# A macaron block (feed-forward, state-space mixer, feed-forward): per-batch totals joined one step earlier, the last batch finished on VectorE, the head of a batch by halves of the channels

### What is the reference?

```python
# x: (4, 512, 128) float32; D_INNER 256, D_STATE 16, 8 experts with hidden size 512
def mixer(x):
    xb, z = split(x @ in_proj_w)
    xb = silu(causal_depthwise_conv(xb) + conv_b)
    dt_r, b, c = split(xb @ x_proj_w)              # 8, 16, 16 columns
    dt = softplus(dt_r @ dt_proj_w + dt_proj_b)
    a = -exp(A_log)
    # per channel d and state s, over time t:
    state = exp(dt * a) * state + dt * b * xb
    y = sum_s(state * c)
    return ((y + D_param * xb) * silu(z)) @ out_proj_w

def ffn(x):
    gate = x @ W_gate
    mask = softmax(where(gate >= second_largest(gate), gate, -inf))
    h = relu(einsum('bsd,edh->bseh', x, W1) + b1)
    y = einsum('bseh,ehd->bsed', h, W2) + b2
    return (y * mask[..., None]).mean(axis=-2)

x = x + 0.5 * ffn(layernorm(x))
x = x + mixer(layernorm(x))
x = x + 0.5 * ffn(layernorm(x))
```

### Which lines change?

The even total takes in the last state but one as before; then the totals are joined, once the odd total holds state 13, and the last state's product is added to the joined total in `u`. For the last batch this addition and the gating are done on VectorE by halves (`end0`, `end1`), not on GpSimd. The operations dt, dt*u and the first injection of a batch are issued by halves, each with a signal of its own. The normalisation negates the mean once and adds it, where it subtracted it. The sequences of steps of all engines are new.

```diff
--- before.py
+++ after.py
@@ -147,7 +147,9 @@
         ld_c = [sem(f"ld_c{q}") for q in range(NRING // 2)]
         m_dtproj, m_soft, m_dt, m_dtu = sem("m_dtproj"), sem("m_soft"), sem("m_dt"), sem("m_dtu")
         m_inject, m_sum = sem("m_inject"), sem("m_sum")
+        m_first = sem("m_first")
         m_even, m_odd, m_join = sem("m_even"), sem("m_odd"), sem("m_join")
+        m_end = [sem(f"m_end{h}") for h in range(NH)]
         m_decay, m_scan, m_read = ([sem(f"{name}{h}") for h in range(NH)] for name in ("m_decay", "m_scan", "m_read"))
         m_skip, m_y, m_outproj, m_epi = sem("m_skip"), sem("m_y"), sem("m_outproj"), sem("m_epi")
         stored = sem("stored")
@@ -166,32 +168,32 @@
             pe=dict(a="turn", b="vec", c="gate", d="mask", e="unit", f="tr", g="mturn", h="inproj", i="xproj", j="dtproj",
                     k="outproj"),
             dve=dict(a="w1_low", b="ln", c="xlow", d="route", e="weigh", f="scale", g="epi", h="mixer_weights", i="mln",
-                     j="m_xlo", k="conv", l="dt", m="dtu", n="scan0", o="read0", p="scan1", q="read1", r="mepi"))
+                     j="m_xlo", k="conv", l="dt", m="dtu", n="scan0", o="read0", p="scan1", q="read1", r="mepi", s="end0", t="end1"))
 
...
         def steps(engine):
@@ -231,6 +233,7 @@
             m, at = i // (S - 1), i % (S - 1)
             return S * m + at + (at > 0)
 
+        SUMS = 2
         EVENS, ODDS = (S - 2) // 2, (S - 4) // 2
 
         def added(n):
@@ -336,17 +339,18 @@
             nc.gpsimd.memset(xpad[:, :, :, 0:TAPS - 1], 0.0).then_inc(const_set, 1)
             pool.wait_ge(const_set, 2)
 
-            def normalise(src, mv, rstd, norm, ln, power, norm_free, normed, n):
+            def normalise(src, mv, rstd, norm, ln, power, norm_free, normed, n, frees=1):
                 pool.wait_ge(ln, 2 * n + 2)
                 nc.gpsimd.tensor_scalar(rstd[:, :], mv[:, :, 1], EPS, None, ALU.add).then_inc(power, 1)
+                nc.gpsimd.tensor_scalar(mv[:, :, 0], mv[:, :, 0], -1.0, None, ALU.mult)
                 pool.wait_ge(power, 2 * n + 1)
                 nc.gpsimd.tensor_tensor(rstd[:, :], rstd[:, :], neg_half[:, :], ALU.pow).then_inc(power, 1)
                 pool.wait_ge(power, 2 * n + 2)
                 if n > 0:
-                    pool.wait_ge(norm_free, n)
+                    pool.wait_ge(norm_free, frees * n)
                 for t in range(TT):
                     ins = nc.gpsimd.tensor_scalar(norm[:, t, :], src[:, t, :], mv[:, t, 0:1], rstd[:, t:t + 1],
-                                                  ALU.subtract, ALU.mult)
+                                                  ALU.add, ALU.mult)
                 ins.then_inc(normed, 1)
 
             for st, n in steps("pool"):
@@ -358,26 +362,32 @@
                 if st == "norm":
                     normalise(xres[:, n % B, :, :], f_mv, f_rstd, f_norm, f_ln, f_pow, f_gated, f_normed, n)
                 if st == "mnorm":
-                    normalise(xres[:, n, :, :], m_mv, m_rstd, m_norm, m_ln, m_pow, m_dt, m_normed, n)
+                    normalise(xres[:, n, :, :], m_mv, m_rstd, m_norm, m_ln, m_pow, m_dt, m_normed, n, NH)
                 if st == "inject":
                     m, pair = n // S, n // 2
                     if n >= NINJ:
                         pool.wait_ge(m_scan[0], n - NINJ + 1)
                         pool.wait_ge(m_scan[1], n - NINJ + 1)
-                    if n % S == 0:
-                        pool.wait_ge(m_dtu, m + 1)
                     if n % 2 == 0:
                         pool.wait_ge(ld_b[pair % (NRING // 2)], 16 * (pair // (NRING // 2)) + 16)
+                    if n % S == 0:
+                        for h in range(NH):
+                            pool.wait_ge(m_dtu, NH * m + h + 1)
+                            nc.gpsimd.tensor_tensor(inject[:, n % NINJ, h, :], dtu[:, m % 2, h, :], b_bc[:, n % NRING, :], ALU.mult)\
+                                .then_inc(m_first if h == 0 else m_inject, 1)
+                        continue
                     bcast = b_bc[:, n % NRING, :].unsqueeze(1).to_broadcast([P, NH, T])
                     nc.gpsimd.tensor_tensor(inject[:, n % NINJ, :, :], dtu[:, m % 2, :, :], bcast, ALU.mult).then_inc(m_inject, 1)
                 if st == "sum":
                     n = summed(n)
                     m, s_ = n // S, n % S
-                    total = u[:, m % 2, :, :] if s_ % 2 == 0 else y_odd[:, :, :]
+                    total = u[:, m % 2, :, :] if s_ % 2 == 0 or s_ == S - 1 else y_odd[:, :, :]
                     pool.wait_ge(m_read[0], n + 1)
                     pool.wait_ge(m_read[1], n + 1)
                     if s_ == 0:
                         pool.wait_ge(m_skip, m + 1)
+                    elif s_ == S - 1:
+                        pool.wait_ge(m_join, m + 1)
                     elif s_ != 3:
                         pool.wait_ge(*added(n - 2))
                     if s_ < S - 2:
@@ -387,10 +397,11 @@
                     else:
                         nc.gpsimd.tensor_tensor(total, total, read[:, n % NREAD, :, :], ALU.add).then_inc(m_sum, 1)
                 if st == "join":
-                    pool.wait_ge(m_sum, 2 * n + 2)
+                    pool.wait_ge(m_sum, SUMS * n + 1)
+                    pool.wait_ge(*added(S * n + S - 3))
                     nc.gpsimd.tensor_tensor(u[:, n % 2], u[:, n % 2], y_odd[:, :, :], ALU.add).then_inc(m_join, 1)
                 if st == "gather":
-                    pool.wait_ge(m_join, n + 1)
+                    pool.wait_ge(m_sum, SUMS * n + 2)
                     pool.wait_ge(m_gz, NH * (n + 1))
                     nc.gpsimd.tensor_tensor(zg[:, n % 2], u[:, n % 2], zg[:, n % 2], ALU.mult).then_inc(m_y, 1)
 
@@ -450,7 +461,7 @@
                         act.wait_ge(const_set, 2)
                         act.wait_ge(mix_prep, 1)
                     if m > 0:
-                        act.wait_ge(m_dt, m)
+                        act.wait_ge(m_dt, NH * m)
                     nc.scalar.activation(conv[:, h, :], xpad[:, m % 2, h, 0:T], ACT.Identity, scale=conv_sb[:, h, 0:1],
                                          bias=convb_sb[:, h:h + 1]).then_inc(m_tap0, 1)
                 if st == "silu_u":
@@ -479,14 +490,14 @@
                     act.wait_ge(m_soft, SOFTS * m + NH + h + 1)
                     nc.scalar.activation(dt_abs[:, h, :], dt_abs[:, h, :], ACT.Ln, bias=1.0).then_inc(m_soft, 1)
                 if st == "skip":
-                    act.wait_ge(m_dtu, n + 1)
+                    act.wait_ge(m_dtu, NH * (n + 1))
                     for h in range(NH):
                         ins = nc.scalar.activation(u[:, n % 2, h, :], u[:, n % 2, h, :], ACT.Copy, scale=dskip_sb[:, h:h + 1])
                     ins.then_inc(m_skip, 1)
                 if st in ("decay0", "decay1"):
                     h, m, s_ = int(st[-1]), n // S, n % S
                     if s_ == 0:
-                        act.wait_ge(m_dt, m + 1)
+                        act.wait_ge(m_dt, NH * m + h + 1)
                     if n > 0:
                         act.wait_ge(m_read[h], n)
                     nc.scalar.activation(d_ps[h][:, :], dt[:, m % 2, h, :], ACT.Exp,
@@ -606,7 +617,11 @@
                     nc.tensor.matmul(head_bank(st, n)[:, :], dtw_sb[2 * S:, h * P:(h + 1) * P], proj_sb[2 * S:, :],
                                      start=True, stop=True).then_inc(m_dtproj, 1)
                 if st == "outproj":
-                    pe.wait_ge(m_y, n + 1)
+                    if n < B - 1:
+                        pe.wait_ge(m_y, n + 1)
+                    else:
+                        for h in range(NH):
+                            pe.wait_ge(m_end[h], 2)
                     side_free(st, n)
                     for t in range(TT):
                         cols = slice(t * P, (t + 1) * P)
@@ -712,18 +727,23 @@
                                                    scalar=conv_sb[:, h, k:k + 1], in1=conv[:, h, :],
                                                    op0=ALU.mult, op1=ALU.add).then_inc(m_conv, 1)
                 if st == "dt":
-                    dve.wait_ge(m_soft, SOFTS * (n + 1))
-                    nc.vector.scalar_tensor_tensor(out=dt[:, n % 2, :, :], in0=dt_lin[:, :, :], scalar=0.0, in1=dt_abs[:, :, :],
+                    m, h = n // NH, n % NH
+                    dve.wait_ge(m_soft, SOFTS * m + 2 * NH + h + 1)
+                    nc.vector.scalar_tensor_tensor(out=dt[:, m % 2, h, :], in0=dt_lin[:, h, :], scalar=0.0, in1=dt_abs[:, h, :],
                                                    op0=ALU.max, op1=ALU.add).then_inc(m_dt, 1)
                 if st == "dtu":
                     dve.wait_ge(m_dt, n + 1)
-                    dve.wait_ge(m_u, NH * (n + 1))
-                    if n >= 2:
-                        dve.wait_ge(m_inject, S * (n - 1))
-                    nc.vector.tensor_tensor(dtu[:, n % 2, :, :], dt[:, n % 2, :, :], u[:, n % 2, :, :], ALU.mult).then_inc(m_dtu, 1)
```

(49 more changed lines are left out.)

### Where does the old version spend its time?

One profiled execution on the slowest core, in us unless ns is written; L12 is line 12 of the kernel. 1 busy time (PEld: TensorE's weight loads), 2 busy tenths in 40 slices (PEclk: granted clock), 3 DMA queues, 4 the chain that ended last, 5 costly groups with the idle time before them and its releaser, 6 DMA issues.

```text
span 522.5 us, 5929 instructions
## 1 busy us (share of the span) xinstructions
PE 484.8 (93%) x1705; PEld 292.8 (56%) x1705; DVE 353.6 (68%) x602; ACT 338.3 (65%) x532; POOL 326.0 (62%) x240
## 2 busy tenths in 40 slices
PE   2999999999998799999899987988998999999997
PEld 1666666456665356656456544445565665666664
DVE  2324134369979888899899899989998989231111
ACT  2554545997767986587997565887856756344442
POOL 3311412069995779995889996587999877740000
PEclk9999999999999999999999999979999999999999
DMA  7840200358898885979797458799878897005000
GB/s 225 241 141 1 82 1 0 109 218 243 162 283 204 229 215 139 256 162 258 200 243 281 119 124 201 164 253 252 252 195 221 210 278 154 1 0 179 4 0 22
DMA packets 33084, 85.22 MB, mean 163 GB/s; under 512 B 4134, under 2 KB 12764, under 8 KB 33052
## 3 DMA queue, kind: packets, MB, share of 16 engines
q1 hardware_dynamic: 25564, 57.58, 33.8%
q0 software_dynamic: 7488, 27.27, 27.7%
HBM read 56.13 MB, written 1.44 MB: 110 GB/s over the span
## 4 chain that ended last, share of the span: by engine, by line
PE 50%; DVE 15%; issue 11%; POOL 10%; ACT 9%; DMA 4%; DVEq 0%; POOLq 0%; ACTq 0%
PE ye_ps L553 23%; PE z_ps L542 20%; DVE d_ps L728 7%; POOL inject L372 3%; DVE read L741 3%; DMA u<-read 3%; POOL f_xT L348 2%; PE yt_ps L567 2%; ACT d_ps L492 2%; ACT hid L431 2%; POOL conv L348 1%; DVE y_part L693 1%; DVE conv L711 1%; DMA y_odd<-read 1%; PE side_ps L606 1%
## 5 line engine op out<-in xcount | busy, mean ns | idle before, releaser
L553 PE MATMUL ye_ps<-hid,w 128*128 128x512 f32 x512 | 264.6, 599 | 4.0 <-DVE y_part L693 4.0
L431 ACT ACTIVATE hid<-z_ps,vec_cols 128x512 f32<-128x512 f32 x256 | 172.5, 682 | 109.0 <-PE z_ps L542 108.0
L542 PE MATMUL z_ps<-f_xhi,w_hi 128*128 128x512 f32 x256 | 180.4, 705 | 6.6 <-ACT hid L431 6.0
L372 POOL TENSOR_TENSOR inject<-dtu,b_bc 128x1024 f32<-128x1024 f32 x64 | 161.1, 2663 | 24.5 <-DVE dtu L723 20.7
L728 DVE TENSOR_TENSOR_SCAN d_ps<-d_ps,inject 128x512 f32<-128x512 f32 x128 | 153.3, 1220 | 14.2 <-ACT d_ps L492 10.0
L492 ACT ACTIVATE d_ps<-xpad,a_neg 128x512 f32<-128x512 f32 x128 | 86.8, 687 | 40.9 <-DVE read L741 38.6
L553 PEld LDWEIGHTS ye_ps<-hid,w 128*128 128x128 f32 x512 | 96.9, 190 | 27.9 <-issue 5.7
L693 DVE SCALAR_TENSOR_TENSOR y_part<-ye_ps,vec_cols,mask_bc 128x512 f32<-128x512 f32 x64 | 47.2, 740 | 88.3 <-PE ye_ps L553 62.7
L542 PE MATMUL z_ps<-f_xhi,w_lo 128*128 128x512 f32 x256 | 102.5, 400 | 0.0
L542 PE MATMUL z_ps<-f_xlo,w_hi 128*128 128x512 f32 x256 | 102.2, 399 | 0.1
L357 POOL TENSOR_TENSOR y_part<-y_part 128x512 f32<-128x512 f32 x30 | 44.3, 1497 | 84.0 <-DVE y_part L693 84.0
(11 more groups left out here) (100 smaller groups left out, 342.9 us busy)
## 6 DMA issues: line engine op xcount, KB each, us to landing
mask_bc<-mask_dram SPq DMA_DIRECT2D x32, 512.0 KB, 6.2
b_bc<-bc_dram SPq DMA_DIRECT2D x32, 512.0 KB, 4.9
c_bc<-bc_dram SPq DMA_DIRECT2D x32, 512.0 KB, 6.5
u<-read POOLq DMA_DIRECT2D x28, 512.0 KB, 6.0
y_odd<-read POOLq DMA_DIRECT2D x24, 512.0 KB, 6.8
w<-in_L_ffn_W_dram SPq DMA_DIRECT2D x4, 512.0 KB, 7.1
b_bc<-in_L_ffn_W_dram SPq DMA_DIRECT2D x6, 256.0 KB, 5.8
xres<-in_L_attn_x_dram SPq DMA_DIRECT2D x4, 256.0 KB, 5.5
```

Source lines behind the costliest of these rows:

```text
L372: nc.gpsimd.tensor_tensor(inject[:, n % NINJ, :, :], dtu[:, m % 2, :, :], bcast, ALU.mult).then_inc(m_inject, 1)
L431: nc.scalar.activation(hid[:, n % NHB, :], z_ps[n % 2][:, :], ACT.Relu, bias=vec_cols[:, i:i + 1]).then_inc(f_relu, 1)
L542: mm = nc.tensor.matmul(z_ps[n % 2][:, :], w[:, i // HT, cols], v[:, g % 2, :], start=(k == 0), stop=(k == 2))
L553: nc.tensor.matmul(ye_ps[e % 2][:, :], w2[:, e % E, ht, :], hid[:, v % NHB, :], start=(ht == 0), stop=(ht == HT - 1)).then_inc(f_down, 1)
```

### How long did it take before?

| quantity | value |
|---|---|
| time, median of 3 | 526.37 us |
| profiled execution: its time / its span | 524.74 / 522.5 us |
| TensorE busy | 484.8 us (93%) |
| VectorE busy | 353.6 us (68%) |
| ScalarE busy | 338.3 us (65%) |
| GpSimd busy | 326.0 us (62%) |
| chain that ended last, by engine | PE 50%, DVE 15%, issue 11%, POOL 10%, ACT 9%, DMA 4% |

### What happened to the run time?

New time over old: 1.0106, so slower.

The changed kernel takes 530.55 us, the median of 8 runs (528.36 to 534.08), against 526.06 us for the kernel before in its 8 runs: ratio 1.0106, 95% interval 1.0072 to 1.0139. It is slower by about 1%. Its profiled execution took 530.0 us, with a span of 528.2 us. Ratios leave out executions in a slower state of the chip; for the kernel with the operations of before under the new orders these are two of four, so that its ratio means 546 us beside a median of 549.96, and its trace is of one of them, so that only its holds are read.

The account below looks back on a forecast made before the run. TensorE was taken to bound the tail, and VectorE's scans, reads and scalings the earlier stretches where TensorE idles. 526.4 - 4 (halves) - 2 (early join, new orders) + 1 (added operations) gave about 521; predicted 521.3 us, range 512 to 530.

Parts of the forecast that it names:

- The tail is full, and little of the earlier end counts: End of last mixer: output projection could start 3 to 4 us earlier, but TensorE is full there, so little was counted.
- The halves take away 4 of 7.4 us of exposed waiting: Each batch's head on VectorE: half operations save 4 us of 3.4 us logarithm waiting and 4.0 us for injections.
- The split operations and the negated mean add under 1 us that matters: Cost term for the split operations and the negated mean: under 1 us, entered in the sum as +1.
- the 6 us of gain in the sum: Savings: 4 us at batch heads; 2 us from joining early and new orders closing TensorE idle time.
- The new orders close some of TensorE's idle time: TensorE at 150-200 and 300-350: may close some of 14.8 us idle; 2 us counted together with joining early.
- The rival named beforehand: New orders queue a scaling or relu behind a scan, idling TensorE in another stretch; near 533 us, slower by over 1% 0.15.

### Why was the prediction wrong?

**The outcome and its main cause.** The forecast was 521.3 us, with a range of 512 to 530; the kernel takes 530.55 us where it took 526.06, ratio 1.0106. The main cause is that an operation of VectorE with two SBUF inputs is held (it lasts longer than its own work) while GpSimd adds or multiplies SBUF tensors, for as long as GpSimd does so without a break, and that one such operation, a 0.19 us product of the gate's mask, now lasts 4.83 us, with TensorE waiting 6.2 us for it. One added wait on GpSimd that keeps the injections away from that product, with nothing else changed, brings the kernel to 524.39 us. So this one hold, with what follows from it, costs 6.2 us, more than the whole loss of 4.5 us, and the remaining parts of the change together gain a little (ratio 0.9975, interval 0.9945 to 1.0005, not clear of no gain).

**The tail is full, and little of the earlier end counts.** The sizes held. From 430 to 460 TensorE is busy 30.00 of 30 us. From VectorE's last product to the output projection it was 8.0 us (443.68 to 451.63) and is 4.3 us (454.23 to 458.48): 3.7 us saved, where 3 to 4 were forecast. But it sits behind mixers that end later: the last product comes 10.5 us later, and so the last output projection 6.9 us later. That little of an earlier end counts was not tested by itself.

**The halves take away 4 of 7.4 us of exposed waiting.** This did not happen. VectorE's waits for the logarithm and for injections were 3.4 and 4.0 us and are 7.3 and 3.2 us, 6.1 us of the 7.3 in the first batch. The first batch's scans do start 4.8 us earlier (107.3 instead of 112.1), but the halves are not shown to do it: under the orders of before they start at 109.7 with all the changed operations, and at 109.7 too with the negated mean alone. And the second half of dt*u has two SBUF inputs and meets the injection of the first half: with the halves under the orders of before each of the four was held 0.95 us.

**"The split operations and the negated mean add under 1 us that matters."** This is the step that failed: the term was put at under 1 us without a reason, and the sum had no term for what the change does to the operations that it leaves alone. The negated mean alone, put into the kernel before, costs 7.2 us (533.45 against 526.26 us), although it shortens GpSimd's normalising operations from 791 to 459 ns. Shorter GpSimd work let injections reach `gshift` and `gexp`, held 5.6 and 6.3 us; two added waits that part them brought that kernel to 519.89 us, below the kernel before. The split dt*u adds the four holds of 0.95 us, 3.8 us in all. In the changed kernel itself the negated mean was not taken out, so which part of the change brought the injections beside the mask's product is not known. The sum treated the duration of a VectorE operation as its own, taken from a mean in a row. It depends on what GpSimd does at that moment. Nor did the 6 us of gain in the sum appear: without that one hold the changed kernel is 1.3 us faster than the kernel before (524.39 against 525.73 us), with other holds still in it. The page of before had the sign of it: the convolution's mean was 1063 ns where its neighbours of the same size (740 ns for the scaling) were steady, and two of its 24 took 3.41 and 5.74 us beside injections.

**The new orders close some of TensorE's idle time.** They closed none: the 14.8 us in which TensorE idled from 150 to 200 and from 300 to 350 are now 15.5 us, and its busy time from 200 to 250 fell from 49.23 to 43.76 us. The rival named beforehand (another stretch in which TensorE idles, at a lower clock, 533 us) had the symptom and nearly the time, but gave another cause: it blamed a scaling or a relu queued behind a scan. Nor are the new orders bad and the new operations good, or the reverse: the new operations under the orders of before took 535.4 us and the operations of before under the new orders about 546, both slower than the two kernels. The holds do not explain the second of these, whose VectorE is held 25.6 us where the changed kernel's is held 26.8. A likely reason, not shown, is that a fixed sequence is tuned to the durations it was made with.

**Who contends, and for how long.** The Trainium skill, page "SBUF — State Buffer", section "Who interferes with whom", says that a VectorE instruction with two SBUF inputs contends with a GpSimd instruction that reads SBUF. The same page of the Trainium skill, section "Summary: rules for kernel authors", says that in this case the second of the two to issue is blocked until the first finishes. The traces agree on VectorE's side: reading its logits from PSUM, `gshift` took 0.19 us in the same place where `gkeep` behind it, with two SBUF inputs, took 5.26 us. They differ on GpSimd's side: the normalising operations read SBUF too, and beside them `gshift` took 0.24 us in the kernel before. They differ on how long: where two or three GpSimd operations follow each other, the held operation waits for all of them and not for the first alone. The measurements decide here.

**What stays open.** The hold of 5.1 us on `gshift` near 336 was not removed by itself in the changed kernel, so its price is not measured. In a kernel whose `gshift` read from PSUM, so that this hold fell on the operation behind it, and that left out the product of the mask with the reciprocal of its sum, the time was 4.2 us lower than with the one added wait (520.23 against 524.39 us), and batch 3's scans took 89.7 us instead of 95.1. The lower clock (0.974 against 0.987) goes along with TensorE's idle stretches: 6.8 us at half clock begin at 249, inside its wait for the mask, and are gone with the one added wait. How much of the 6.2 us is the clock's was not separated; an estimate from two traces is 2 us, as TensorE's four transposes of the mask and the four products behind them took 1.01 and 3.45 us at half clock, and 0.60 and 1.88 us with the wait.

### What carries over to other kernels?

Look for equal operations with unequal durations: compare the largest with the median of a group on VectorE, and where it is several times as long (5, 8 and 25 times here), look at what GpSimd runs beside it, since a hold counts as busy time and not as a wait. Keep short VectorE operations that another engine waits for away from runs of GpSimd operations, by reading one input from PSUM or by letting GpSimd wait some tenths of a microsecond; one such wait was worth 6 us here, and two 13.6 us. Reading from PSUM only moved one hold to the next operation. Go by the hold that another engine waits for and not by their sum: 19.3 us of holds went with 533.45 us, and 23.2 us with 524.39. After a change to GpSimd's durations, even to shorter ones, read the VectorE rows again before trusting an order tuned on the old ones.

### What did the runs show of the hardware?

- A held operation of VectorE waits for the whole run of GpSimd operations: 4.6 to 5.6 us behind two injections of 2.6 to 3.0 us each, and 6.3 us behind a pair sum and two injections.
- What holds is an injection or a pair sum, which multiply or add two SBUF tensors. GpSimd's normalising operations, with one SBUF tensor and per-partition values, do not: beside them the gate's operations lasted at most 0.18 us longer than alone in any of the eight traces.
- It goes the other way too. In the kernel before, dt*u ran from 270.75 to 271.97 in its usual 1.22 us, and the pair sum that started at 270.92 is recorded with 2.17 us, against a mean of 1.50.
- By the recorded times the held operation can start first. With the negated mean `gshift` starts at 220.88 and the injection at 221.34, and `gshift` is held; GpSimd was issuing an accumulating DMA (220.78 to 221.87) at that moment, with the injection behind it. With a wait that lets `gshift` pass, the injection starts at 221.31. This suggests that the order was settled before the injection's recorded start. Giving way cost GpSimd nothing.
- GpSimd's operation of 128x128 with a per-partition mean and scale took 791 ns as subtract and multiply and 464 ns as add and multiply.
